# GpSimd waits for ring slots gather by gather instead of eight at a time

### What is the reference?

```python
edge_index = jnp.stack([src, dst])
xn = _layernorm(x, axis=-1)
x = x + _L0_gnn_ref(xn, edge_index, W, b) + _L0_mix_ref(xn[None], Wqkv, Wout, gamma)[0]
x = x + _L0_ffn_ref(_layernorm(x, axis=-1)[None], router_w, w1, b1, w2, b2)[0]

def _L0_gnn_ref(input_matrix, adjacency, W, b):
    src, dst = adjacency
    neigh_sum = segment_sum(input_matrix[src], dst, num_segments=6250)
    deg = segment_sum(ones, dst, num_segments=6250)
    h = concatenate([input_matrix, neigh_sum / maximum(deg, 1.0)[:, None]], axis=-1)
    out = relu(h @ W + b)
    return out / maximum(norm(out, axis=-1, keepdims=True), 1e-12)
```

### What was edited?

The constant for eight is gone. The wait stands ahead of every gather from the 25th on (j >= 24), for one more freed slot; the first 24, whose slots are free from the start, have none. `stand_alone` is one semaphore increment by the engine itself on a semaphore that nothing waits for; it stands behind each wait.

```diff
-GATHERS_PER_WAIT = 8
...
             for j in range(GATHER_TILES):
-                if j % GATHERS_PER_WAIT == 0:
-
-                    pool.wait_ge(tiles_used, j + GATHERS_PER_WAIT)
+                if j >= RING:
+
+                    pool.wait_ge(tiles_used, j + 1)
                     stand_alone(pool, passed)
                 if j == PLACE_SLOT:
                     pool.wait_ge(cleared, 2)
                 gather(idx[:, DENSE_TILES + j:DENSE_TILES + j + 1], j % RING, landed[j % RING])
```

### What did one profiled run look like?

How to read it: one execution, slowest core, us unless ns; L and a number is a source line. 1 busy time by engine, 2 the same in 40 slices (tenths; PEclk the granted TensorE clock), 3 DMA queues, 4 the chain that set the end, 5 groups by cost and what they waited for, 6 DMA issues and landing times.

```text
span 2433.1 us, 34393 instructions
## 1 busy us (share of the span) xinstructions
PE 1851.1 (76%) x11044; PEld 1449.7 (60%) x11044; DVE 1222.2 (50%) x4533; ACT 685.0 (28%) x1736; POOL 1277.6 (53%) x1310
## 2 busy tenths in 40 slices
PE   0578877878748787787887787877778777777888
PEld 0355555666526665666666666666666666666677
DVE  8322222442235555455555555555555555555576
ACT  6333333332202222222222222222222222222233
POOL 1655565464655654655555555655555555545510
PEclk9899999998868988988989998988998989988999
DMA  7445554443642332322332332332332322322310
GB/s 256 140 147 158 161 158 142 121 118 106 183 120 79 98 94 66 100 77 85 98 89 80 90 94 83 94 89 76 91 92 84 90 85 85 90 81 84 92 42 13
DMA packets 144715, 251.14 MB, mean 103 GB/s; under 512 B 28046, under 2 KB 96062, under 8 KB 144542
## 3 DMA queue, kind: packets, MB, share of 16 engines
q0 software_dynamic: 62352, 170.35, 24.6%
q1 hardware_dynamic: 82190, 78.59, 10.1%
HBM read 216.74 MB, written 32.09 MB: 102 GB/s over the span
## 4 chain that ended last, share of the span: by engine, by line
PE 47%; another core or an unknown queue 22%; DVE 11%; issue 11%; ACT 8%; DMA 1%; SPq 1%; POOL 0%; DVEq 0%; POOLq 0%; ACTq 0%
PE ps_hidden L867 9%; PE ps_expert L878 9%; PE ps_zone L653 3%; PE ps_zone L655 3%; PE ps_proj L832 3%; PE ps_proj L805 2%; PE ps_proj L835 2%; ACT sb_stage L1039 2%; PE ps_zone L697 2%; PE ps_turned L662 2%; PE ps_zone L699 2%; PE ps_hidden L761 2%; PE ps_proj L761 2%; PE ps_expert L687 1%
## 5 line engine op out<-in xcount | busy, mean ns | idle before, releaser
L609 POOL DMA_INDIRECT sb_ring<-xn_table,sb_idx x1299 | 1270.1, 978 | 1050.4 <-PE ps_zone L655 485.3
L878 PE MATMUL ps_expert<-sb_arena,sb_stage 128*128 128x256 f32 x1568 | 444.7, 408 | 61.4 <-DVE sb_arena L1531 34.0
L1039 ACT ACTIVATE sb_stage<-ps_hidden,sb_b_col 128x128 f32<-128x128 f32 x784 | 241.7, 365 | 874.3 <-remote 469.1
L867 PE MATMUL ps_hidden<-sb_arena 128*128 128x128 f32 x3136 | 458.5, 293 | 27.7 <-ACT sb_stage L1039 21.0
L867 PEld LDWEIGHTS ps_hidden<-sb_arena 128*128 128x128 f32 x3136 | 415.8, 206 | 64.6 <-issue 30.7
L1531 DVE SCALAR_TENSOR_TENSOR sb_arena<-ps_expert,sb_small,sb_arena 128x256 f32<-128x256 f32 x392 | 189.0, 482 | 337.1 <-remote 211.6
L653 PE MATMUL ps_zone<-sb_ring,sb_onehot 128*128 128x256 f16 x1299 | 336.6, 287 | 22.6 <-issue 12.4
L878 PEld LDWEIGHTS ps_expert<-sb_arena,sb_stage 128*128 128x128 f32 x1568 | 287.4, 204 | 99.5 <-issue 58.3
L655 PE MATMUL ps_zone<-sb_ring,sb_onehot 128*128 128x257 f16 x1299 | 337.1, 288 | 6.2 <-issue 6.2
L655 PEld LDWEIGHTS ps_zone<-sb_ring,sb_onehot 128*128 128x128 f16 x1299 | 133.5, 103 | 62.6 <-issue 19.3
L653 PEld LDWEIGHTS ps_zone<-sb_ring,sb_onehot 128*128 128x128 f16 x1299 | 134.6, 104 | 51.5 <-issue 14.5
(11 more groups left out here) (175 smaller groups left out, 2267.8 us busy)
## 6 DMA issues: line engine op xcount, KB each, us to landing
sb_ring<-xn_table,sb_idx POOLq DMA_INDIRECT x1299
keys_values<-sb_stage SPq DMA_DIRECT2D x49, 256.0 KB
sb_stage<-keys_values SPq DMA_DIRECT2D x96, 128.0 KB
sb_sums<-x SPq DMA_DIRECT2D x7, 896.0 KB, 11.1
sb_stage<-x SPq DMA_DIRECT2D x49, 128.0 KB
xn_transposed<-sb_stage SPq DMA_DIRECT2D x49, 128.0 KB
sb_arena<-xn_transposed SPq DMA_DIRECT2D x49, 128.0 KB
sb_arena<-x SPq DMA_DIRECT2D x49, 128.0 KB
```

The source lines that it names most:

```text
L609: pool.indirect_dma_start(ring3[:, place, 0:2 * D], None, table, bass.IndirectOffsetOnAxis(tile_idx, 0)).then_inc(signal, 16)
L867: mm = pe.matmul(hidden[e % 2][:, j * P:(j + 1) * P], w1_sb[:, e, c, j * P:(j + 1) * P], halves(tokens_t[b % 2])[:, c, :], start=c == 0, s ...
L878: mm = pe.matmul(expert[e % 2][:, 0:D], halves(act_h[e % len(act_h)])[:, c, :], w2_sb[:, e, c, :], start=c == 0, stop=c == KC - 1, skip_gr ...
L1039: ins = act.activation(halves(act_h[e % len(act_h)])[:, j, :], hidden[e % 2][:, j * P:(j + 1) * P], ACT.Gelu, bias=b1_col[:, e * KC + j:e ...
```

### How fast was the old version?

| | kernel before |
|---|---|
| time, median of three runs | 1843.61 us (1839.23 to 1846.73) |
| profiled execution, span | 2433.1 us |
| profiled execution, its own time apart from the span | not recorded |
| PE (TensorE matmul) busy | 1851.1 us, 76% |
| PEld (weight load) busy | 1449.7 us, 60% |
| DVE (VectorE) busy | 1222.2 us, 50% |
| ACT (ScalarE) busy | 685.0 us, 28% |
| POOL (GpSimd) busy | 1277.6 us, 53% |
| gathers, L609 on POOL | 1299, 1270.1 us busy, mean 978 ns, the first at 66.9 us, the last at 2331.0 us |
| mean granted TensorE clock | 0.908 of full |

### What was predicted before the run?

TensorE was taken to set the pace, with GpSimd limiting at most in a stretch of the timed run. Free waits and earlier gather starts summed to 0 to -9 us, likeliest -3, giving 1841 us, range 1824 to 1855.

### What happened to the run time?

New time over old: 0.9972, so close to no change.

Ten runs of each kernel on the same chip: the changed kernel takes 1837.18 us (median, 1832.44 to 1841.84), the kernel before 1842.11 us. The ratio is 0.9972 with a 95% interval of 0.9961 to 0.9983: faster by 0.28%, about 5 us, surely more than nothing and less than 0.5%.

The account below looks back on a forecast made before the run.

Parts of the forecast that it names:

- 0 to -9 us, likeliest -3: Predicted sum for the whole kernel: the change in time from earlier gather starts, with met waits taken as free.
- a head start of 3.5 gathers at 1.28 us that may count once or twice: In a stretch where GpSimd limits, starting gathers 3.5 earlier on average saves 4.5 us, once or twice.
- TensorE sets the pace in the profile, not GpSimd: Where the change acts, GpSimd idles 638 us for slots TensorE has not freed; TensorE waits only 9.4 us for gathers.
- the step that laid GpSimd's own work over the timed run: 1299 gathers make 1660 us, from 67 us on 1727, leaving at most about 37 us of GpSimd idle when timed.
- 1844 - 80 = 1764: Last gather of the timed run: issued some 80 us (102 in the profile, scaled) before the end of 1844.
- Even under the old rule a group of eight starts when its first tile is 17 tiles ahead of its use: Gathers before the change: already issued 17 tiles ahead, so GpSimd's idle time before bursts lies off the path.
- A wait that is already met costs nothing visible: The 1,112 added waits with increments: free, since gathers behind a wait and behind none both show 0.30 us idle.
- the way to 1865 us: If GpSimd limits, 1,112 waits at 0.03 us add 33 us, less slack; slower by over 0.5% had chance 0.13.

### Why was the prediction right, and where its reasons were not?

The main cause: from about 620 us to its last gather at about 1750 us GpSimd starts a gather every 1.26 us without a pause, and the kernel ends 87 to 89 us behind the last one, so the time depends on how many gathers GpSimd has started when that stretch begins. Ahead of it TensorE is at times slow to free slots, and GpSimd stands with a ring that its rule calls full. The old rule did so with 17 to 24 tiles outstanding, 20.5 on average, the new one at 24. The kernel gained 5 us (1842.11 to 1837.18, ratio 0.9972). What shows that it is this lead: with 20 slots and single waits the time is that of the old rule (1842.80 against 1842.83 us); with waits for sixteen slots it is 16.5 us longer, and 14 gathers fewer have started by 620 us; with single waits from gather 424 on alone nothing is gained (ratio 1.0001), with single waits up to gather 640 alone all of it (0.9959). With single waits only up to gather 424 the gain was lost again (0.9993), because the first wait for eight slots behind the border, with the ring still full, held GpSimd for 4.32 us. The profiles fit but don't prove it: the idle time ahead of the gathers was 472.5 us before and 468.4 and 467.1 us in two profiles of the changed kernel, 4 to 5 us less, and 470.4 us in a kernel that starts its gathers by the old rule and gained nothing.

"0 to -9 us, likeliest -3": measured -5. The term behind it, a head start of 3.5 gathers at 1.28 us that may count once or twice, is the mechanism that the runs showed: 4.5 us if it counts once, 5 measured. That the size fits so well is in part luck. The same average gives 5 us more for waits for sixteen slots, which cost 16.5 us, because GpSimd then stands on further occasions; and for waits for four it gives a ratio of 0.9986, where 0.9970 was measured (0.9954 to 0.9987).

"TensorE sets the pace in the profile, not GpSimd": true of that profile, wrong for the timed run. The profile that this was read from had a span of 2433.1 us, and in it GpSimd was idle 638 us for slots (154 times the 0.30 us that stand ahead of any gather included, and 152.5 us whose releaser the profile doesn't name) and TensorE waited 9.4 us for gathers, all of it in the first 200 us. Profiled again at a span of 1838.3 us the same kernel shows 39.4 and 41.4 us. A gather took the same in both (median 949 and 946 ns); TensorE was the slow one in the long profile (busy 1851.1 us at a granted clock of 0.908 and idle some 582 us, against 1657.7 us at 0.983 and 181 us), so GpSimd's slack there belonged to that execution; why it ran so is not known. What saved the forecast was the step that laid GpSimd's own work over the timed run, 1299 x (0.978 + 0.30) us from 67 us on, and found at most 37 us of slack in 1844; the second profile has some 22 us (472.5 us of idle time less 55 us ahead of the first gather and 0.304 us ahead of each other one). The last gather starts at 1751.6 us, and the estimate was 1844 - 80 = 1764.

"Even under the old rule a group of eight starts when its first tile is 17 tiles ahead of its use": true and beside the point. It says that TensorE doesn't starve at once. But a lead not taken while TensorE is slow is missing hundreds of microseconds later, when GpSimd can't catch up.

"A wait that is already met costs nothing visible": right, and on the path. With a wait ahead of every gather from the ninth on, 1,128 more, each for the level of the old rule, the ratio was 0.9997 (0.9986 to 1.0007). That closes the way to 1865 us: its 0.03 us a wait came from no row, and the upper end of the interval leaves 1.2 ns. The Trainium skill, in "DMA: Bandwidth & Descriptors", section "Anatomy of one DMA", says that any semaphore wait of a DMA happens on the issuing sequencer before dispatch. The traces agree in so far as the same 0.30 us stand between two gathers with a wait or without one, so the check of the semaphore is hidden in them.

Why the gain was not larger: the ring's rule only shifts a start, by 3.5 gathers on average; it can't change the pace. What gained more was the schedule. With 2.52 tiles a step instead of 2.6, so that 16 and not 28 steps are left without a tile at the end, the kernel before takes 1824.08 us (ratio 0.9897) and the changed one 1826.10 us (0.9919). Then no matmul of a gathered tile waits for a gather behind 620 us, the change to the waits gains nothing measurable any more (the intervals, 0.9877 to 0.9917 and 0.9898 to 0.9940, overlap), and 2.52 tiles a step is the better version of both.

Open: why single executions differ by 10 us and more, and whether waits for four slots (0.9970) and single ones (0.9972) differ at all.

### What carries over to other kernels?

A producer that can't catch up later must not stand earlier while there is a free slot. How coarsely it waits counts as lost ring depth (waits for eight on 24 slots took the time of single waits on 20), and more than its average once it stands on further occasions (waits for sixteen). A wait that is met was free here. Before gaining on such waits, compare the producer's bare work (count times pace) with the timed span: where the two are within some per cent, spread the demand over the steps first, which was worth 18 us here against 5. And where the profiled span is far from the timed one, as 2433 from 1844 us here, take only per-instruction durations from it, no waits, and don't read who limits from it.

### What did the runs show of the hardware?

Indirect gathers of 128 rows of 1 KB leave GpSimd at 0.95 us each with 0.30 us between them, every 1.25 to 1.26 us, over 1100 us without a pause, whatever waits that are met stand between; 1,128 more waits and increments cost at most 1.3 us in all, by the upper end of the interval.

One profiled execution of a kernel was 590 us longer than its timed runs while each gather kept its duration; the next profile of the same kernel was within 3 us of its own timed execution. The Trainium skill, in "DMA: Bandwidth & Descriptors", section "Anatomy of one DMA", gives about 2 us for the fixed cost of such a DMA; here the median from issue to landing was 2.8 us, with the moving of the 128 KB in it. What this latency is worth to the kernel no run here shows.
